# Graph layer with mixture of experts: the two 64-row edge products of a node tile issued alternately, each into its own bank

## What was changed

Pairs become buckets q and q+4 of a tile, so that each half of the rows holds 64 consecutive nodes. `up` is one stage: for each of four sets of planes it issues the matmul of rows 0 to 63 and then that of rows 64 to 127, into different banks (1 and 2; the ninth plane, for which these have no room, goes to free columns of banks 3 and 4). ScalarE squares both halves in one stage, the ninth planes first; VectorE reduces both halves in one stage, in quarter 3. `n1` and `n2`, which write banks 3 and 4, wait until the ninth planes are read (`left_sb`). `gate` stands before `turn_h`. The buckets grow from 196 to 200, so the zero-filled array grows with them, and there are two more pairs to sum.

```diff
-NB = -(-N // (2 * W)) * 2
+NB = NT * (L // W)
-ZREPS = 84
+ZREPS = 80
...
-            by_pair = srt.rearrange("(b m p s) r -> b p m s r", b=PAIRS, m=2, s=SLOTS)
+            by_pair = srt.rearrange("(t m q p s) r -> t q p m s r", t=NT, m=2, q=4, s=SLOTS)
...
+            def squares(t, par):
+                act.wait_ge(s["up_ps"], t + 1 + 2)
+                act.wait_ge(s["n1_ps"], t + 1)
+                act.activation(sq[par][:, 0, PLANES - 2, :], ps[3][:, D:D + 4 * W], ACT.Square)
+                act.activation(sq[par][:, 1, PLANES - 2, :], ps[4][:, D + NE:D + NE + 4 * W], ACT.Square).then_inc(s["left_sb"], 1)
+                act.activation(node[par][:, 0, :].rearrange("p (h n) -> p h n", h=2), halves[:, :, 0:4 * W], ACT.Identity, bias=bup[:, :])
+                act.activation(sq[par][:, :, 0:S3, :].rearrange("p h s n -> p h (s n)"), halves[:, :, 4 * W:4 * W * (1 + S3)], ACT.Square)
+                act.activation(sq[par][:, :, S3:PLANES - 2, :].rearrange("p h s n -> p h (s n)"), halves[:, :, 4 * W * (1 + S3):],
+                               ACT.Square).then_inc(s["up_sb"], 1)
...
-                stages(take_sums, (((2, squares(0), 0),), ((4, turned_h, 0), (7, gathered, 0), (6, gelu(0), 0)), ((2, squares(1), 0),),
+                stages(take_sums, (((2, squares, 0),), ((7, gathered, 0), (4, turned_h, 0), (6, gelu(0), 0)), (),
                                    ((3, silu, 0), (6, gelu(1), 0), (5, turned_x, 0))), act.Fori)
...
+            def up(t, par, alone=0):
+                pe.wait_ge(s["nx_ready"], t + 1)
+                pe.wait_ge(s["up_sb"], t + 1)
...
+                for k, a, n_, spots in ((2, PLANES - 1, 1, ((3, D), (4, D + NE))), (0, 0, 1, ((1, 0), (2, 0))),
+                                        (1, 1, S3, ((1, 4 * W), (2, 4 * W))), (2, 1 + S3, S5 - 1, ((1, 4 * W * (1 + S3)), (2, 4 * W * (1 + S3))))):
+                    for h, (bank, lo) in enumerate(spots):
+                        rows = slice(h * P, (h + 1) * P)
+                        done = nc.tensor.matmul(ps[bank][:, lo:lo + 4 * W * n_], wup[rows, k, :],
                                                 nx[par][rows, 4 * W * a:4 * W * (a + n_)], start=True, stop=True)
+                done.then_inc(s["up_ps"], 1)
...
-                stages(sums, (((2, up(0), 0),), ((3, n1, 0), (4, turn_h, 0), (7, gate, 0), (6, lift(0), 0)),
-                              ((2, up(1), 0), (4, n2, 0), (7, logits, 0)), ((6, lift(1), 0), (5, turn_x, 0))), pe.Fori)
+                stages(sums, (((2, up, 0),), ((3, n1, 0), (7, gate, 0), (6, lift(0), 0), (4, turn_h, 0)),
+                              ((4, n2, 0), (7, logits, 0)), ((6, lift(1), 0), (5, turn_x, 0))), pe.Fori)
...
-                stages(next_hot, (((1, pairx, 0),), ((2, norms(0), 0),), ((3, norm_in, 5),), ((3, norm_out, 2), (2, norms(1), 0))), dve.Fori)
+                stages(next_hot, (((1, pairx, 0),), (), ((3, norm_in, 5),), ((3, norm_out, 2), (2, norms, 0))), dve.Fori)
```

More of the change, by code:

```diff
@@ L105, in gnn_moe @@
         xnt = hid.rearrange("p t (k n) -> p t k n", k=2)
-        agg = arena[:, 0:(PAIRS + 2) * BW].rearrange("p (q s w) -> p q s w", s=PLANES, w=W)
-        at = (PAIRS + 2) * BW
+        agg = arena[:, 0:PAIRS * BW].rearrange("p (q s w) -> p q s w", s=PLANES, w=W)
+        at = PAIRS * BW
         ring = []
@@ L154, in gnn_moe @@
         at_node = at
-        node = [take(3 * L).rearrange("p (k q h w) -> p k q h w", k=3, q=4, h=2) for _ in range(2)]
+        node = [take(3 * L).rearrange("p (k n) -> p k n", k=3) for _ in range(2)]
         u = [take(D) for _ in range(2)]
@@ L199, in gnn_moe @@
         zeros_m = sb("zeros_m", [L, MREC // 2])
-        xT = sb("xT", [L, PAIRS + 2, W])
+        xT = sb("xT", [L, PAIRS, W])
         ident = sb("ident", [L, L])
@@ L246, in gnn_moe @@
         oix = [sb(f"oix{n}", [L, 1], I32) for n in range(4)]
-        ps = [ctx.enter_context(nc.psum_tensor(f"bank{n}", [L, 512], F32)) for n in range(8)]
+        ps = [ctx.enter_context(nc.psum_tensor(f"bank{n}", [L, 512], F32)) for n in (0, 3, 4, 5, 6, 7)]
+        halves = ctx.enter_context(nc.psum_tensor("bank12", [L, 2, 512], F32))
+        ps[1:1] = [halves[:, 0, :], halves[:, 1, :]]
         names = """turns ld_idx ld_edge ld_w0 ld_w ld_late zfill zfill_m zeros_set msets consts tbl_out v
@@ L253, in gnn_moe @@
             oh_w ohs_ready agg_ps agg_sb
-            nx_ready up_ps up_sb red_sb n1_ps n1_read ln_m ln_e ln_r ln_v hid_v sil_in sil_out th_ps th_sb y_ps y_read
+            nx_ready up_ps left_sb up_sb red_sb n1_ps n1_read ln_m ln_e ln_r ln_v hid_v sil_in sil_out th_ps th_sb y_ps y_read
             xf_ready tx_ps tx_sb h_ps h_sb g4_ps g4_sb g_ps g_read
@@ L397, in load_bucket @@
                     sp.wait_ge(s["agg_ps"], b + 1)
-                sp.dma_start(ring[j], by_pair[bass.ds(b, 1), :, :, :, :].rearrange("b p m s r -> (b p) m s r")).then_inc(ld_ring[j], 16)
+                sp.dma_start(ring[j], by_pair[bass.ds(2 * i + j // 4, 1), j % 4, :, :, :, :].rearrange("t p m s r -> (t p) m s r")).then_inc(ld_ring[j], 16)
             def general():
@@ L536, in _ @@
                           zeros.unsqueeze(1).broadcast_to([L, ZREPS, zcols])).then_inc(s["zfill"], 16)
-            for n_, k in (("agg_sb", 1), ("up_sb", 2), ("sil_out", 2), ("th_sb", 1), ("tx_sb", 2), ("g4_sb", 1),
+            for n_, k in (("agg_sb", 1), ("up_sb", 1), ("sil_out", 2), ("th_sb", 1), ("tx_sb", 2), ("g4_sb", 1),
                           ("h_sb", 2), ("mt_sb", 2), ("mh_sb", 2)):
@@ L652, in tile @@
                 def tile(t, par):
-                    for run in (squares(0), squares(1), silu, turned_h, turned_x, gelu(0), gelu(1), gathered):
+                    for run in (squares, silu, turned_h, turned_x, gelu(0), gelu(1), gathered):
                         run(t, par)
@@ L688, in _ @@
         def _(pe):
-            for n_, k in (("agg_ps", RING), ("up_ps", 4), ("n1_ps", 2), ("th_ps", 2), ("tx_ps", 2), ("g4_ps", 1), ("my_ps", 2)):
+            for n_, k in (("agg_ps", RING), ("up_ps", 2), ("n1_ps", 2), ("th_ps", 2), ("tx_ps", 2), ("g4_ps", 1), ("my_ps", 2)):
                 pe.sem_inc(s[n_], k)
@@ L728, in proj_t @@
                         done = nc.tensor.matmul(ps[3 + g % 2][h * P:(h + 1) * P, 0:(t1 - t0) * 4 * W], wdn[:, k, :],
-                                                xnt[:, t0:t1, k, :].rearrange("p t (q h w) -> p h t q w", q=4, h=2)[:, h, :, :, :],
+                                                xnt[:, t0:t1, k, :].rearrange("p t (h n) -> p h t n", h=2)[:, h, :, :],
                                                 start=(k == 0), stop=(k == 1))
@@ L798, in sums @@
                 done.then_inc(s["agg_ps"], 1)
[L801 to L807, removed]
+            def up(t, par, alone=0):
+                pe.wait_ge(s["nx_ready"], t + 1)
+                pe.wait_ge(s["up_sb"], t + 1)
+                if alone:
+                    pe.wait_ge(s["n1_read"], t + 1)
+                    pe.wait_ge(s["y_read"], t + 1)
+                    pe.wait_ge(s["g_read"], t + 3)
+                else:
+                    if not (isinstance(t, int) and t < 1):
+                        pe.wait_ge(s["n1_read"], t)
+                    if not (isinstance(t, int) and t < 4):
+                        pe.wait_ge(s["y_read"], t - 2)
+                for k, a, n_, spots in ((2, PLANES - 1, 1, ((3, D), (4, D + NE))), (0, 0, 1, ((1, 0), (2, 0))),
[3 more added lines that the diff above has]
+                        done = nc.tensor.matmul(ps[bank][:, lo:lo + 4 * W * n_], wup[rows, k, :],
@@ L808, in run, with n1 @@
                                                 nx[par][rows, 4 * W * a:4 * W * (a + n_)], start=True, stop=True)
[L809 to L813, removed]
+                done.then_inc(s["up_ps"], 1)
+            def n1(t, par, alone=0):
+                pe.wait_ge(s["red_sb"], t + 1)
                 pe.wait_ge(s["n1_read"], t + 1)
+                pe.wait_ge(s["left_sb"], min(t + 2, NT) if isinstance(t, int) else t + 2 - alone)
@@ L815, in n1 @@
                 for k in range(3):
-                    done = nc.tensor.matmul(ps[3][:, 0:D], node[par][:, k, :, :, :].rearrange("p q h w -> p (q h w)"),
+                    done = nc.tensor.matmul(ps[3][:, 0:D], node[par][:, k, :],
                                             wn1[:, k, :], start=(k == 0), stop=(k == 2))
@@ L823, in turn_h @@
                 pe.wait_ge(s["tx_sb"], t + 1 + alone)
+                if not alone and not (isinstance(t, int) and t < 3):
+                    pe.wait_ge(s["g4_sb"], t - 1)
                 turn(hs[par], 5).then_inc(s["th_ps"], 1)
@@ L829, in n2 @@
                 pe.wait_ge(s["y_read"], t + 1)
+                pe.wait_ge(s["left_sb"], min(t + 3, NT) if isinstance(t, int) else t + 3 - 2 * alone)
                 if alone:
@@ L861, in gate @@
                 pe.wait_ge(s["tx_sb"], (min(t + 2, NT) if isinstance(t, int) else t + 2 - alone) + 2)
```

(30 more changed lines are left out.)

## The program it belongs to

```python
_x = x @ W_down + b_down
l0_pair = _x[j] * rbf_r * factor_r
agg0 = jax.ops.segment_sum(l0_pair, i, num_segments=N)
agg1 = jax.ops.segment_sum(l0_pair[:, None, :] * sph_v1, i, num_segments=N)   # 3 planes
aggh = jax.ops.segment_sum(l0_pair[:, None, :] * sph_v0, i, num_segments=N)   # 5 planes
l0_node = _x * agg0 @ W_up0 + b_up0
l1_node = jnp.sum(jnp.square(_x[:, None, :] * agg1 @ W_up1), axis=1)
lh_node = jnp.sum(jnp.square(_x[:, None, :] * aggh @ W_uph), axis=1)
node = jnp.concatenate([l0_node, l1_node, lh_node], axis=-1)
h = jax.nn.silu(_layernorm(node @ W_n1 + b_n1, ln_g, ln_b))
x = x + (h @ W_n2 + b_n2 + layernorm(x))
# then, on layernorm(x): H = gelu(xf @ W1 + b1); gate = H @ Wg + bg; the best expert's H @ Wd[e] + bd[e]
```

## Where the time went without the edit

| of the kernel before | value |
|---|---|
| profiled execution: its own time / its span | 1345.48 us / 1343.6 us |
| TensorE (PE) busy | 741.8 us, 55% |
| VectorE (DVE) busy | 624.5 us, 46% |
| ScalarE (ACT) busy | 428.2 us, 32% |
| GpSimd (POOL) busy | 502.2 us, 37% |
| chain that ended last, by engine | PE 41%, POOL 28%, issue 17%, DVE 5%, DMA 4% |
| the zero fill of the bucket array, issue to landing | 83.5 us |
| edge products (L807), first form: calls, busy, mean | x300, 68.7 us, 363 ns |

### Its profile

One profiled execution on the slowest core, in us unless ns is written; L12 is line 12 of the kernel. 1 busy time (PEld: TensorE's weight loads), 2 busy tenths in 40 slices (PEclk: granted clock), 3 DMA queues, 4 the chain that ended last, 5 costly groups with the idle time before them and its releaser, 6 DMA issues.

```text
span 1343.6 us, 22603 instructions
## 1 busy us (share of the span) xinstructions
PE 741.8 (55%) x6796; PEld 637.6 (47%) x6797; DVE 624.5 (46%) x1684; ACT 428.2 (32%) x1005; POOL 502.2 (37%) x538
## 2 busy tenths in 40 slices
PE   1804222132231322311068999999998607999996
PEld 1703222122221321211045777777776506999896
DVE  7515545354463544634078776776764200111111
ACT  0203312122121221220013556556567303443432
POOL 0003777777777777778601000000001070111111
PEclk9999665565665556655588999999999858999999
DMA  9998443242342333315953222222208041111110
GB/s 325 308 301 236 124 129 116 91 129 87 121 129 78 129 101 107 128 45 114 194 152 82 56 65 65 61 61 68 61 0 282 1 188 58 50 54 45 57 44 28
DMA packets 112774, 150.11 MB, mean 112 GB/s; under 512 B 28498, under 2 KB 75304, under 8 KB 112470
## 3 DMA queue, kind: packets, MB, share of 16 engines
q1 hardware_dynamic: 65414, 88.38, 21.9%
q10 hardware_dynamic: 30608, 35.58, 10.5%
q0 software_dynamic: 16704, 25.54, 5.7%
HBM read 90.93 MB, written 59.15 MB: 112 GB/s over the span
## 4 chain that ended last, share of the span: by engine, by line
PE 41%; POOL 28%; issue 17%; DVE 5%; DMA 4%; ACT 2%; POOLq 1%; SPq 0%; DVEq 0%; ACTq 0%
POOL sorted_edges L462 27%; PE bank L840 15%; PE bank L937 7%; PE bank L795 6%; PE bank L807 4%; DMA pair_table_parts<-arena 3%; PE bank L816 2%; PE bank L833 2%; PE bank L695 1%; PE bank L866 1%; PE bank L711 1%; POOLq L462 1%; PE bank L703 1%; ACT work L622 1%; ACT work L634 1%
## 5 line engine op out<-in xcount | busy, mean ns | idle before, releaser
L462 POOL DMA_INDIRECT sorted_edges<-work x416 | 415.5, 999 | 249.0 <-issue 249.0
L761 PE MATMUL bank<-arena 128*128 128x64 bf16 x1248 | 71.1, 234 | 336.4 <-DVE work L1128 149.1
L761 PEld LDWEIGHTS bank<-arena 128*128 128x128 bf16 x1248 | 65.7, 126 | 341.0 <-ACT arena L559 149.2
L840 PE MATMUL bank<-work,w_sb 128*128 128x128 f32 x1728 | 214.5, 281 | 4.7 <-ACT work L667 2.9
L840 PEld LDWEIGHTS bank<-work,w_sb 128*128 128x128 f32 x1728 | 204.7, 195 | 15.6 <-issue 10.7
L634 ACT ACTIVATE work<-bank,b1c 128x128 f32<-128x128 f32 x432 | 120.0, 376 | 161.0 <-PE bank L840 160.8
L479 POOL TENSOR_SCALAR v<-mv 128x2 f32<-128x2 f32 x27 | 10.5, 387 | 346.9 <-DVE mv L1250 299.7
L795 PE MATMUL bank<-work,arena 128*64 128x144 f32 x1176 | 96.1, 300 | 59.8 <-DVE work L1192 56.2
L572 ACT ACTIVATE work<-work 128x16 f32 (+1 forms) x52 | 8.8, 223 | 372.6 <-DMA sorted_edges<-work 372.6
L1109 DVE TENSOR_TENSOR work<-work 128x48 f32 (+3 forms) x52 | 10.5, 234 | 237.5 <-DMA sorted_edges<-work 237.5
L1192 DVE TENSOR_TENSOR work<-arena 128x864 f32<-128x864 f32 x98 | 103.7, 1058 | 34.5 <-PE bank L795 29.9
(11 more groups left out here) (177 smaller groups left out, 1104.6 us busy)
## 6 DMA issues: line engine op xcount, KB each, us to landing
arena<-in_dst_row SPq DMA_DIRECT2D x52, 512.0 KB, 5.5
sorted_edges<-arena ACTq DMA_DIRECT2D x1, 21756.0 KB, 83.5
arena<-sorted_edges SPq DMA_DIRECT2D x98, 222.0 KB, 2.6
arena<-in_edge_attr SPq DMA_DIRECT2D x26, 512.0 KB
sorted_tokens<-zeros_m ACTq DMA_DIRECT2D x1, 8481.0 KB, 51.6
arena<-in_L_ffn_Wd SPq DMA_DIRECT2D x8, 1024.0 KB, 12.6
work<-sorted_tokens SPq DMA_DIRECT2D x29, 257.0 KB, 2.7
sorted_edges<-work POOLq DMA_INDIRECT x416
```

Source lines behind the costliest of these rows:

```text
L462: gp.indirect_dma_start(out=srt[:, :], out_offset=bass.IndirectOffsetOnAxis(ap=posi[par][:, c:c + 1], axis=0), in_=rec[par][:, c, :], in_o ...
L761: done = nc.tensor.matmul(ps[5 + n % 2][:, t * P:(t + 1) * P], pick[n][:, t, :], xwin[n][:, j, :], start=(j == 0), stop=(j == 2))
L840: done = nc.tensor.matmul(out_[:, m * L:(m + 1) * L], w1_sb[:, k, (lo + m) * L:(lo + m + 1) * L], a[:, k, :], start=(k == 0), stop=(k == 1))
```

## Measured

Run time went down by 2.8%.

The changed kernel takes 1301.54 us (median of four runs, 1300.69 to 1307.13) against 1340.42 us on the same chip: 38.9 us less, ratio 0.9721 with a 95% interval of 0.9692 to 0.975, so between 33.5 and 41.3 us. The prediction was 1312 us in a range of 1300 to 1326.

The account below looks back on a forecast made before the run. The prediction took TensorE to bound the fused part, at 14.49 us per step. From 1341 us it took 33 us for the shorter steps and added 4 us for fill and pairs, giving 1312 us, range 1300 to 1326.

Parts of the forecast that it names:

- Overlap of the row halves: Edge products of both row halves: if they overlap, about 1.3 us instead of 2.56 us, saving 1.25 us per step.
- The gate: TensorE's gate, moved ahead of the turn: removes a wait of 0.66 us for ScalarE's copy.
- The new wait of n1: n1 waits until ScalarE, late after the previous step's activations, has read the ninth planes: an estimated 0.5 us given back.
- The count of steps: Fused part: net 1.4 us saved per step over 25 steps, 35 us, taken as 33.
- The 4 us added for the larger fill and two more pairs: Longer zero fill (2% of 83.5 us) and two more pairs: cost about 4 us.
- The time for a failed overlap: Case in which only the overlap of the halves fails: kernel at about 1330 us; no separate chance given.
- VectorE: right that it fits: VectorE's 10.5 us of work per step still fit into 13.1 us, though waits for GpSimd leave little room.
- The rival of the prediction: VectorE's joined reduction delays each step 0.2 us; with failed overlap and n1's wait, about 1350 us; chance of slower 0.04.

## Review

### Why the prediction was right, and which of its terms was off

**The main cause.** TensorE set the step's length before and, but for 0.05 us, after, and the change took time out of its queue in two places: the edge products of the two halves of the rows run at the same time (2 x 1.28 us became 1.40 us per step), and the gate no longer waits for ScalarE's copy of the turned rows (0.65 us of waiting, 0.74 us of step). The step went from 14.49 to 12.65 us, and the fused part from 390.4 to 354.2 us. Tried apart, on another chip, the gate alone made the kernel 16 us faster, and the edge products without the gate about 20 us, and the two shares sum to the whole within their noise (0.0123 and 0.0163 against 0.0279).

**Overlap of the row halves: right, and nearly to the size.** The prediction had only overlapping halves of the columns to go by and estimated 1.3 us for both row halves; it is 1.40 us, a saving of 1.16 and not 1.25 us. With the products issued one half after the other, still in one stage and in separate banks, they took 1.90 us: in that run the second half started about 0.5 us behind the first, ahead of products of the first half that the kernel had issued before it. So 0.66 us of the 1.16 come from putting the halves side by side in one stage and 0.50 us, about 10 us of the kernel, from taking turns. The Trainium skill says in "TensorEngine Tiling (Array Packing)", Key Properties, that different tiles of the array can load weights and multiply in parallel; the trace agrees, with 1.40 against 2.56 us. The Trainium skill says in the same page's Gotcha 1 that different row tiles write to different banks and cannot access one bank at the same time; no run here had both halves in one bank.

**The gate: right.** The prediction took 0.66 us from the idle time in front of it. Putting the gate back behind the turn made the step 0.74 us longer, and moving it alone in the kernel before made the step 0.74 us shorter: the wait of 0.65 us, and a gate that takes 0.57 instead of 0.64 us when it has not just waited.

**The new wait of n1: the term that was ten times too large.** The prediction charged 0.5 us per step because n1 must wait until ScalarE has read the ninth planes, and ScalarE gets to them late. The wait exists, but it costs 0.05 us: in the early steps, where the reads end in time, a step takes 12.60 us, which is the 14.49 us of before less 1.16 and 0.74 to within 0.01; from 797 us on n1 starts each time 0.14 us after the second read ends, and a step takes 12.65 us. With those two reads moved behind the three others n1 again started 0.14 us after them, but the step became 13.78 us, and the kernel took 1336.77 us in its one run, on a chip where the kernel before took 1346.11 us. Two things stand against the charge. The reads' records overlap the copy in front of them and each other, so the second one ended 0.23 us after the copy (at 847.40 against 847.17 us). And the paired products, at 1.40 us, end 0.12 us later than one half did, which gives ScalarE that much more time.

**The count of steps: too high, which hid part of that.** The prediction had 35 us from 25 steps of 1.4 us and took 33. By the starts of n1 in the two traces, 19 steps became shorter, from 275.3 to 240.5 us together. The two steps ahead of them, while the pipeline fills and TensorE waits for others (27.97 of 35 us busy between 690 and 725 us), took 20.4 us before and 21.8 us after, and the last three, while it drains, 31.2 and 31.1 us; the stretch behind the last n1 gave 3.6 us more. Too small a saving per step and too many steps thus came near each other, 33 forecast against 36.2 us in the fused part, and that is luck in part; the kernel's time lies 1.5 us inside the lower end of the range.

**The 4 us added for the larger fill and two more pairs: not seen.** The fill landed after 83.2 to 84.9 us in the three other runs of the new size and after 83.5 and 84.4 us with the old one. The extra pairs, two sums of 0.89 us, lie inside the fused part and were not tried apart. Without the 4 us and with the measured 36 us the sum would have been 1341 - 36 = 1305 us; what is left to 1301.54 us is within the measured interval of 33.5 to 41.3 us less.

**The time for a failed overlap: a wrong sum.** The prediction gave about 1330 us if only the overlap failed. Its own terms, 0.66 us for the gate less 0.5 us for n1 over 25 steps and 4 us on top, make about 1341 us; 1330 comes out only if n1's wait is left out.

**VectorE: right that it fits.** It went to 29.83 of 35 us and TensorE to 34.95; from n1 to n1 no piece of the chain is VectorE's. The rival of the prediction, a later start of each step because VectorE's joined reduction stands before the next step's first sums, did not come about.

### What to carry to other kernels

Two products that use different halves of the rows ran at the same time here, close to each other in the queue and writing separate banks; gather such products in one stage first (0.66 us of 1.16 here) and issue them by turns for the rest. Before charging a new wait, look on the timeline at when the reader's records end, not at the sum of their durations: two short reads ended 0.23 us behind a copy here, and the wait was 0.05 us and not 0.5. A gap between a read's end and the product that waits for it need not be slack: compare it with the same gap where the wait is certain (0.14 us in both). When a stage borrows free columns of another stage's bank, read those columns first: the same reads at the end cost 1.13 us per step.

### What the runs showed of the hardware that was not expected

TensorE did not keep to the order of its queue between row halves. With one half's products issued entirely ahead of the other's, records of 64 columns of the second half started at 853.64 and 853.75 us, before the first half's 256 columns at 853.86 us, and the two halves together took 1.90 us where 2 x 1.28 us were the price in separate stages. Why the second half starts 0.50 us behind and not at once stays open.
